# Sums of squares of the q and k heads on ScalarE's accumulators in a fused Mamba and local-attention kernel

## The chip, the cores and the metric

The kernel runs on one core of one Trainium2 chip. The metric is the device time of one execution in microseconds: the median of three runs is 2096.79 us (2093.9 to 2098.83).

## The reference

The input is a sequence of 4096 tokens with 256 features. It is normalized (layer norm without weights) and goes into two branches, whose results are added to the input. One branch is a Mamba block: a projection to 2 x 512 channels, a causal convolution over four tokens, a selective scan with 16 states per channel, a gate and an output projection. The other branch is two layers of local attention with eight heads of 64 features, each followed by a gated feed-forward part. The change concerns this step of the attention layer, which runs on every token, for q and for k:

```python
def l2norm(t):
    return t / jnp.clip(jnp.linalg.norm(t, axis=-1, keepdims=True), 1e-12)
...
q, k, v = jnp.split(h @ wqkv, 3, axis=-1)      # each 512 wide: 8 heads x 64
q = l2norm(q) * qs
k = l2norm(k) * ksc
q, k = rotary_xpos(q, k)                       # q * cos * scale + rotate_half(q) * sin * scale
```

So for each token and each of the 16 heads of q and k one sum of 64 squares is needed; its inverse root scales that head.

## The kernel before

The sequence is worked through in eight chunks of 512 tokens, each chunk in four windows of 128 tokens. With two layers there are eight attention windows `a` = 0 to 7 per chunk (`NA`), each with a q and a k part. Tokens lie on the 128 partitions, heads and features along the free dimension. Every engine has an instruction list written out by hand for one steady pass (`PE_ORDER`, `DVE_ORDER`, `ACT_ORDER`, `POOL_ORDER`, `SP_ORDER`), with lists for the first and the last pass; each list works on two neighbouring chunks at once (a `+` before an item is the later one). Engines take their items strictly in the listed order and wait for each other by semaphores, called signals in the code. The order of the items therefore decides what is late when one item grows: everything behind it on its engine.

Around the change, for each window and for q and for k:

- TensorE projects the window into one PSUM bank (`project`, L1381), 128 x 512.
- ScalarE squares the whole bank into the SBUF tile `sq` (`square`, L1017; items `q(a)` and `k(a)` of its list).
- VectorE (`rotate`, items `turn(q,a)` and `turn(k,a)`) sums `sq` by heads into eight columns of `ssum` (L820), then makes the rotary products out of the PSUM bank: the two sine halves into `rot` (L830, L831) and the cosine product into `sq`, over the squares (L834).
- GpSimd adds `sq` to `rot` by a DMA (`add_rotated`, L1248, items `rot`), and makes the inverse roots from `ssum` in two instructions (`scale_heads`, L1236 and L1239, items `turn`).
- ScalarE scales the eight heads of `rot`, one instruction each (`norm_heads`, L1036, items `turn`), and TensorE transposes them for the scores (`heads`, L1302 through `flip`).

The same three engines carry everything else. VectorE does the scan of the Mamba branch (L754, L761, L768), the row maxima of the scores (L840) and the products of the feed-forward part (L882). ScalarE makes the scan's decay factors (L934), the exponentials of the scores (L1061, which already use an accumulator for the row sums), the copies of PSUM banks (L1069, L1051, L1023, L1026, L1075, L1098), normalizes the rows before the feed-forward part (L964), copies these transposed (`hT`, L1082) and makes the gelu (L1093). A group of 8 instructions per window and part is thus nothing new on ScalarE: L1036 has that form.

Of the kernel before, what the change touches and what calls it, by code (L numbers as in the profile page):

```python
# [15 lines left out]
P = 128  # L16
# [13 lines left out]
HEADS, DH = 8, 64  # L30
# [254 lines left out]
def build(nc, io):  # L285
    f32, bf16 = mybir.dt.float32, mybir.dt.bfloat16
    ALU, ACT = mybir.AluOpType, mybir.ActivationFunctionType
    AX = mybir.AxisListType
    ctx = ExitStack()

    def sb(name, shape, dt=f32):
        return ctx.enter_context(nc.sbuf_tensor(name, shape, dt))
# [42 lines left out]
    x2T = sb("x2T", [P, FT, 1 + T])  # L335
    sq = sb("sq", [P, 2, HEADS * DH])
    rot = sb("rot", [P, 2, HEADS * DH])
    ssum = sb("ssum", [P, 2 * HEADS])
    rnorm = sb("rnorm", [P, 2 * HEADS])
    tabs = sb("tabs", [P, 4, DH])  # L340
# [42 lines left out]
    D16 = 16  # L383
# [16 lines left out]
    xn_ready = Signal("xn_ready", NW)  # L400
    x0_ready = Signal("x0_ready", NW)
    full = [ctx.enter_context(nc.semaphore(f"bank_full{b}")) for b in range(BANKS)]
    xnT_ready = Signal("xnT_ready", 2)
    halo_ready = Signal("halo_ready", 1)
    halo_saved = Signal("halo_saved", 1)
    xin_ready = Signal("xin_ready", NJ)
    xconv_ready = Signal("xconv_ready", NJ)
    xdbl_ready = Signal("xdbl_ready", 1)
    dt_crossed = Signal("dt_crossed", 2)
    dt_ready = Signal("dt_ready", NJ)  # L410
    u_ready = Signal("u_ready", NJ)
    dA_ready = Signal("dA_ready", UNITS)
# [3 lines left out]
    hC_ready = Signal("hC_ready", SUMS)  # L416
# [3 lines left out]
    silu_ready = Signal("silu_ready", NJ)  # L420
    skip_ready = Signal("skip_ready", NJ)
    gated = Signal("gated", NJ)
    branch_added = Signal("branch_added", 2)
# [1 line left out]
    x2T_carried = Signal("x2T_carried", 1)  # L425

    NA = LAYERS * NW
    sq_ready = Signal("sq_ready", 2 * NA)
    ssum_ready = Signal("ssum_ready", 2 * NA)
    ssum_clipped = Signal("ssum_clipped", 2 * NA)  # L430
    rnorm_ready = Signal("rnorm_ready", 2 * NA)
    tabs_ready = Signal("tabs_ready", NA)
    sine_ready = Signal("sine_ready", 2 * NA)
    rotary_ready = Signal("rotary_ready", 2 * NA)
    rot_added = [Signal(f"rot_added_{x}", D16 * NA, primed=0) for x in "qk"]
    normed = Signal("normed", 2 * HEADS * NA)
    v_ready = Signal("v_ready", NA)
    qT_ready = Signal("qT_ready", NA)
    kT_ready = Signal("kT_ready", NA)
    nmax_ready = Signal("nmax_ready", PAIRS * NA)  # L440
    probs_ready = Signal("probs_ready", HEADS * NA)
    pT_ready = Signal("pT_ready", PAIRS * NA)
    rinv_ready = Signal("rinv_ready", NA)
    o_done = Signal("o_done", PAIRS * NA)
    rb_ready = Signal("rb_ready", NA)
    oT_ready = Signal("oT_ready", NA)
    x1_ready = Signal("x1_ready", NA)

    NF = LAYERS * 2
    last_saved = Signal("last_saved", NF)  # L450
    stats2_ready = Signal("stats2_ready", 4 * NF)
    mv2_ready = Signal("mv2_ready", 2 * NF)
# [4 lines left out]
    hn_ready = Signal("hn_ready", 4 * NF)  # L457
    hT_ready = Signal("hT_ready", FT * NF)
    gelu_ready = Signal("gelu_ready", NH * NF)
    hid_ready = Signal("hid_ready", NH * NF)  # L460
    x2_ready = Signal("x2_ready", NF)
# [71 lines left out]
    def bank(it, name):  # L533
        return ring[at[it, name] % BANKS]
# [13 lines left out]
    def filled(it, name):  # L548

        if (it, name) not in at:  # L550
            return memory_set, N_SET
        n = at[it, name]
        return full[n % BANKS], n // BANKS + 1
# [24 lines left out]
    def prime(eng, signals):  # L578
        for s in signals:
            eng.sem_inc(s.sem, s.per_chunk)  # L580
# [141 lines left out]
    @block.vector  # L722
    def _(dve):
        prime(dve, [negated, negated2, stats_ready, mv_ready, u_ready, sine_ready, dBx_ready, h_ready,
                    hC_ready, gated, branch_added, ssum_ready, rotary_ready, nmax_ready, rinv_ready, oT_ready, stats2_ready, mv2_ready, hid_ready])
        dve.wait_ge(consts_loaded, N_CONST * D16)
        dve.wait_ge(memory_set, N_SET)
        dve.tensor_copy(mask[:, :, :], hb[:, 0:2, :]).then_inc(casts_done, 1)
# [12 lines left out]
        def stages(it):  # L741
# [22 lines left out]
            def hC(it, m):  # L764
                g, _, _ = unit(2 * m)
                dve.wait_ge(*h_ready.at(it, 2 * m + 2))
                slot, out = 2 * m % H_RING, 2 * m % DA_RING
                dve.tensor_tensor(dA[:, out:out + 2, :], hb[:, slot:slot + 2, :], bc[:, g % 2, :, 1, :],  # L768
                                  ALU.mult).then_inc(hC_ready.sem, 1)
# [44 lines left out]
            def rotate(name, a):  # L814

                i = "qk".index(name)
                n = 2 * a + i
                dve.wait_ge(*sq_ready.at(it, n + 1))
                dve.wait_ge(*rnorm_ready.at(it, n - 1))
                dve.tensor_reduce(ssum[:, i * HEADS:(i + 1) * HEADS], sq[:, i, :].rearrange("p (h d) -> p h d", d=DH),  # L820
                                  AX.X, ALU.add).then_inc(ssum_ready.sem, 1)
                src = bank(it, (name, a))[:, :].rearrange("p (h d) -> p h d", d=DH)
                cos = tabs[:, 2 * i:2 * i + 1, :].to_broadcast([P, HEADS, DH])
                lo = tabs[:, 2 * i + 1:2 * i + 2, 0:DH // 2].to_broadcast([P, HEADS, DH // 2])
                hi = tabs[:, 2 * i + 1:2 * i + 2, DH // 2:DH].to_broadcast([P, HEADS, DH // 2])
                out = rot[:, i, :].rearrange("p (h d) -> p h d", d=DH)
                dve.wait_ge(*tabs_ready.at(it, a + 1))
                dve.wait_ge(*filled(it, (name, a)))
                dve.wait_ge(*filled(it if a else it - 1, (name + "T", (a - 1) % NA)))
                dve.tensor_tensor(out[:, :, 0:DH // 2], src[:, :, DH // 2:DH], lo, ALU.mult)  # L830
                dve.tensor_tensor(out[:, :, DH // 2:DH], src[:, :, 0:DH // 2], hi, ALU.mult)\  # L831
                   .then_inc(sine_ready.sem, 1)
                dve.wait_ge(*ssum_ready.at(it, n + 1))
                dve.tensor_tensor(sq[:, i, :].rearrange("p (h d) -> p h d", d=DH), src, cos, ALU.mult)\  # L834
                   .then_inc(rotary_ready.sem, 1)

# [56 lines left out]
            def add_mamba(h):  # L893
# [4 lines left out]

            return {"norm": norm, "u": u, "scan": fill,
                    "turn": rotate, "m": row_max, "rinv": invert, "o": heads_out,  # L900
                    "stats": shifted_stats, "h": hidden,
                    "gate": gate, "branch": add_mamba}
# [5 lines left out]

    @block.scalar
    def _(act):  # L910
        prime(act, [x2_ready, x1_ready, dt_ready, xn_ready, x0_ready, hn_ready, skip_ready, normed, last_saved, xnT_ready, xin_ready, xconv_ready, xdbl_ready, dA_ready, silu_ready, sq_ready, v_ready, qT_ready, kT_ready, probs_ready,
                    pT_ready, rb_ready, hT_ready, gelu_ready, x2T_ready])
        act.wait_ge(consts_loaded, N_CONST * D16)
        act.wait_ge(memory_set, N_SET)
# [5 lines left out]
        def stages(it):  # L920
# [90 lines left out]

            def square(i, name, a):
                n = 2 * a + i
                if it or a:
                    act.wait_ge(*rot_added[i].at(it, D16 * a))
                act.wait_ge(*filled(it, (name, a)))
                act.activation(sq[:, i, :], bank(it, (name, a))[:, :], ACT.Square).then_inc(sq_ready.sem, 1)  # L1017

            def heads_out(a):
                l, w = divmod(a, NW)  # L1020
# [96 lines left out]
            def z_gate(j):  # L1117
# [4 lines left out]

            return {"xnT": xnT_out, "in": conv_input, "silu": silu, "xdbl": xdbl_out, "dt": softplus,
                    "q": lambda a: square(0, "q", a), "k": lambda a: square(1, "k", a),
                    "xn": xn_out, "start": start, "hn": normalize, "turn": norm_heads, "last": save_last, "heads": heads_out, "v": v_out, "e": exps, "pT": pT_out, "rb": rb_out, "skip": skip, "hT": hT_out,
                    "h": gelu, "x2T": x2T_out, "wo": add_attention, "w2": add_feed, "z": z_gate, "dA": fill}
# [520 lines left out]
```

## Time and profile before

| | |
|---|---|
| median of three runs | 2096.79 us (2093.9 to 2098.83) |
| span of the profiled execution, first to last instruction | 2098.5 us, 0.3 us below the longest of the three runs |
| mean granted TensorE clock, share of full speed | 0.981 |
| busy share TensorE, VectorE, ScalarE, GpSimd | 91%, 89%, 80%, 52% |
| period of the steady pass | 250.3 us (one wait of ScalarE for L1302, 4.91 us long, ends at 1088.33 and again at 1338.62 us) |

The page names the span as the only time of the profiled execution. Its timeline lists instructions with their start, their length and, in brackets, how long their engine had stood idle before them and which instruction ended that. The lengths of neighbouring instructions of one engine overlap: the time that an instruction takes from its engine is the distance from its start to the start of the next. Below this is called its step.

### The profile page before, as it was taken

The numbers are of one execution on the slowest core, as the hardware profiler recorded it, in microseconds if no ns is written. First come the engines' busy times: TensorE is split into PE (matmuls) and PEld (weight loads), VectorE is DVE, ScalarE is ACT, GpSimd is POOL, SyncE is SP. The second block draws the span as 40 slices with busy tenths as digits, with TensorE's granted clock in tenths as the row PEclk, the third lists the DMA queues.
The fourth block names the chain that finished last, engine by engine and source line by source line (L and its number), as shares of the span: only waits on it lengthen the run. The fifth ranks groups of instructions, "written<-read, shape, count | busy, mean of one in ns | idle before, by whom it ended". The sixth has DMA issues, their size and how long they took to land. (4 is left out here: it accounts for less than half of the span.)

```text
span 2098.5 us, 44037 instructions
## 1 busy us (share of the span) xinstructions
PE 1909.3 (91%) x14080; PEld 1332.5 (63%) x14080; DVE 1866.9 (89%) x2502; ACT 1674.6 (80%) x4124; POOL 1089.5 (52%) x1214
## 2 busy tenths in 40 slices
PE   6679899999999999999999999999999999998897
PEld 2465566766667666566666666676666766665566
DVE  2998999999999999999989999999999999998791
ACT  4867888878878887989779788887887888887772
POOL 3545464565545654555556455455554565555440
PEclk9999999999999999999999999999999999999999
DMA  4699899779897898879897889978989789788772
GB/s 156 175 228 201 193 242 231 176 180 254 199 232 183 198 249 191 225 190 239 202 223 177 214 220 234 222 181 196 239 193 251 170 194 256 169 208 227 196 145 51
DMA packets 131860, 425.52 MB, mean 203 GB/s; under 512 B 13584, under 2 KB 34832, under 8 KB 113072
## 3 DMA queue, kind: packets, MB, share of 16 engines
q0 software_dynamic: 64512, 184.58, 47.8%
q1 hardware_dynamic: 67120, 238.12, 34.1%
q8 instruction: 117, 1.92, 0.3%
q14 instruction: 111, 0.91, 0.1%
HBM read 241.76 MB, written 155.71 MB: 189 GB/s over the span
## 5 line engine op out<-in xcount | busy, mean ns | idle before, releaser
L761 DVE TENSOR_TENSOR_SCAN hb<-dA,state,hb 128x512 f32<-128x512 f32 x512 | 670.6, 1310 | 38.8 <-ACT dA L934 22.7
L1170 POOL DMA_DIRECT2D ysum<-dA x256 | 222.1, 877 | 376.3 <-DVE dA L768 347.3
L934 ACT ACTIVATE dA<-dt_sb,par 128x512 f32<-128x512 f32 x512 | 349.2, 730 | 15.3 <-DMA ysum<-dA 14.1
L754 DVE TENSOR_TENSOR hb<-u_sb,bc 128x1024 f32<-128x1024 f32 x256 | 315.2, 1231 | 24.9 <-POOL state L1154 11.5
L1154 POOL COPY state<-hb 128x2 f32<-128x2 f32 x256 | 206.4, 806 | 251.8 <-DVE hb L761 251.8
L768 DVE TENSOR_TENSOR dA<-hb,bc 128x1024 f32<-128x1024 f32 x256 | 312.4, 1220 | 0.0
L1496 PE MATMUL ring<-hT,w 128*128 128x256 f32 x1280 | 297.2, 389 | 7.1 <-ACT hT L1082 4.1
L1036 ACT ACTIVATE rot<-rot,rnorm 128x64 f32<-128x64 f32 x1024 | 256.4, 340 | 46.4 <-POOL rnorm L1239 44.8
L1496 PEld LDWEIGHTS ring<-hT,w 128*128 128x128 f32 x1280 | 244.1, 194 | 57.6 <-ACT hT L1082 17.5
L1239 POOL TENSOR_TENSOR rnorm<-rnorm,powers 128x8 f32<-128x8 f32 x128 | 266.6, 2083 | 23.5 <-POOL rnorm L1236 22.2
L1061 ACT ACTIVATE probs<-ring,nmax 128x256 f32<-128x256 f32 x512 | 235.0, 483 | 33.0 <-DVE nmax L840 31.8
L1248 POOL DMA_DIRECT2D rot<-sq x128 | 116.4, 918 | 194.9 <-DVE sq L834 175.4
L1381 PE MATMUL ring<-wqkv,xnT 128*128 128x512 f32 x384 | 193.3, 630 | 3.4 <-DVE sq L834 2.2
L1069 ACT ACTIVATE pT<-ring 128x512 f32<-128x512 f32 x256 | 147.3, 614 | 52.8 <-PE ring L1302 31.5
L1381 PE MATMUL ring<-wqkv,x2T 128*128 128x512 f32 x384 | 185.4, 612 | 3.1 <-ACT x2T L1113 2.5
L1302 PE MATMUL ring<-ident,probs 128*128 128x128 f32 x1024 | 147.8, 284 | 35.6 <-ACT probs L1061 32.5
L1515 PE MATMUL ring<-w,hid 128*128 128x256 f32 x768 | 176.5, 379 | 1.4 <-DVE hid L882 1.4
L840 DVE TENSOR_REDUCE nmax<-ring 128x2 f32<-128x512 f32 x256 | 161.7, 683 | 13.8 <-PE ring L1419 13.5
L1302 PEld LDWEIGHTS ring<-ident,probs 128*128 128x128 f32 x1024 | 116.9, 144 | 80.3 <-ACT probs L1061 50.4
L1515 PEld LDWEIGHTS ring<-w,hid 128*128 128x128 f32 x768 | 145.8, 190 | 21.6 <-DVE hid L882 1.8
L1440 PE MATMUL heads_out<-pT,V 128*64 128x128 f32 x2048 | 149.0, 281 | 4.2 <-ACT pT L1069 3.9
L1440 PEld LDWEIGHTS heads_out<-pT,V 128*64 128x64 f32 x2048 | 111.7, 137 | 61.9 <-issue 61.8
(122 smaller groups left out, 3500.4 us busy)
## 6 DMA issues: line engine op xcount, KB each, us to landing
bc<-bc_rows SPq DMA_DIRECT2D x128, 1024.0 KB, 6.0
ysum<-dA POOLq DMA_DIRECT2D x256, 512.0 KB, 7.4
rot<-sq POOLq DMA_DIRECT2D x128, 256.0 KB, 6.2
wqkv<-in_wqkv SPq DMA_DIRECT2D x48, 512.0 KB, 7.7
w<-in_w SPq DMA_DIRECT2D x16, 1408.0 KB, 11.2
w<-in_w SPq DMA_DIRECT2D x16, 896.0 KB, 10.8
tab<-in_tab SPq DMA_DIRECT2D x64, 128.0 KB, 8.9
wo<-in_wo SPq DMA_DIRECT2D x16, 512.0 KB, 9.7
```

What stands on the lines that cost most here:

```text
L754: dve.tensor_tensor(hb[:, slot:slot + 2, :], u_pair, bc[:, g % 2, :, 0, :], ALU.mult)\
L761: dve.tensor_tensor_scan(hb[:, k % H_RING, :], dA[:, k % DA_RING, :], hb[:, k % H_RING, :], state[:, k:k + 1], ALU.mult, ALU.add).then_inc ...
L768: dve.tensor_tensor(dA[:, out:out + 2, :], hb[:, slot:slot + 2, :], bc[:, g % 2, :, 1, :], ALU.mult).then_inc(hC_ready.sem, 1)
L934: act.activation(dA[:, k % DA_RING, :], dt_sb[:, j, :], ACT.Exp, scale=par[:, C_ALOG + n:C_ALOG + n + 1]).then_inc(dA_ready.sem, 1)
L1036: act.activation(rot[:, i, h * DH:(h + 1) * DH], rot[:, i, h * DH:(h + 1) * DH], ACT.Copy, scale=rnorm[:, i * HEADS + h:i * HEADS + h + 1] ...
L1061: act.activation(probs[:, g, odd, :], bank(it, ("s", a, p))[:, hh * 256:(hh + 1) * 256], ACT.Exp, bias=nmax[:, 2 * p + hh:2 * p + hh + 1], ...
L1239: pool.tensor_tensor(rnorm[:, part], rnorm[:, part], powers[:, part], ALU.pow).then_inc(rnorm_ready.sem, 1)
L1302: m = pe.transpose(bank(it, name)[:, b * P:(b + 1) * P], block_, ident[:, :])
L1381: m = pe.matmul(bank(it, name)[:, :], (x2T if l else xnT)[:, ft, off:off + WIN], wqkv[:, ft, i * 512:(i + 1) * 512], start=(ft == 0), stop ...
L1440: m = pe.matmul(obank[odd * DH:(odd + 1) * DH, g * WIN:(g + 1) * WIN], V[:, a // NW, s, h * DH:(h + 1) * DH], pT[:, g % 2, 2 * odd + s, :] ...
L1496: m = pe.matmul(out[:, part * 256:(part + 1) * 256], w1[:, ft, col:col + P], hT[:, ft, :], **edge)
L1515: m = pe.matmul(bank(it, ("w2", f))[:, v * D:(v + 1) * D], hid[:, i, toks], w2[:, i + v if last else i, :], start=False, stop=(i == NH - 1))
```

## The change

ScalarE no longer writes one 128 x 512 square into `sq`. It makes eight squares of 64 columns, one a head, into a new scratch tile `squares`, which nothing reads; each adds its row up in ScalarE's accumulator, which is stored to a column of `ssum`. VectorE's sum by heads and the signal `sq_ready` are gone, and `ssum_ready` is now given by ScalarE. Before its eight squares ScalarE waits for GpSimd to have read the `ssum` of the window before and for its own preceding sums. VectorE's rotary products wait for `ssum_ready` as before they waited for `sq_ready`, and for the DMA that has read `sq` in the window before, which ScalarE waited for until now. The instruction lists of the engines stay as they are.

```diff
             def square(i, name, a):
                 n = 2 * a + i
-                if it or a:
-                    act.wait_ge(*rot_added[i].at(it, D16 * a))
+                act.wait_ge(*ssum_clipped.at(it, n - 1))
+                act.wait_ge(*ssum_ready.at(it, n))
                 act.wait_ge(*filled(it, (name, a)))
-                act.activation(sq[:, i, :], bank(it, (name, a))[:, :], ACT.Square).then_inc(sq_ready.sem, 1)
+                for h in range(HEADS):
+                    part = slice(h * DH, (h + 1) * DH)
+                    m = act.activation(squares[:, part], bank(it, (name, a))[:, part], ACT.Square,
+                                       accum_out=ssum[:, i * HEADS + h:i * HEADS + h + 1])
+                m.then_inc(ssum_ready.sem, 1)
...
             def rotate(name, a):
                 i = "qk".index(name)
                 n = 2 * a + i
-                dve.wait_ge(*sq_ready.at(it, n + 1))
-                dve.wait_ge(*rnorm_ready.at(it, n - 1))
-                dve.tensor_reduce(ssum[:, i * HEADS:(i + 1) * HEADS], sq[:, i, :].rearrange("p (h d) -> p h d", d=DH),
-                                  AX.X, ALU.add).then_inc(ssum_ready.sem, 1)
+                dve.wait_ge(*ssum_ready.at(it, n + 1))
+                if it or a:
+                    dve.wait_ge(*rot_added[i].at(it, D16 * a))
...
-                dve.wait_ge(*ssum_ready.at(it, n + 1))
                 dve.tensor_tensor(sq[:, i, :].rearrange("p (h d) -> p h d", d=DH), src, cos, ALU.mult)\
                    .then_inc(rotary_ready.sem, 1)
```

## Rows read from the trace of the kernel before

**Rows 1.** The page: busy time, share of the span, instructions of each engine.

```profile
PE 1909.3 (91%) x14080; PEld 1332.5 (63%) x14080; DVE 1866.9 (89%) x2502; ACT 1674.6 (80%) x4124; POOL 1089.5 (52%) x1214
```

**Rows 2.** Busy time of each engine in five 50 us stretches, 1088 to 1338, summed.

```profile
sum 250.00, PE 235.30 PEld 164.25 DVE 232.94 ACT 208.61 POOL 135.90; mean PE 47.06 PEld 32.85 DVE 46.59 ACT 41.72 POOL 27.18
```

**Rows 3.** Waits, whole span: waiting line, releaser: total us, times, longest.

```profile
PE ring L1302 <- ACT probs L1061: 32.5, 39, 5.9
PE ring L1302 <- ACT hn L964: 28.7, 24, 5.1
PE ring L1381 <- DVE sq L834: 2.5, 7, 0.4
DVE ssum L820 <- ACT sq L1017: 41.9, 26, 11.3
POOL rnorm L1239 <- POOL rnorm L1236: 22.2, 121, 0.2
```

**Rows 4.** ScalarE's timeline: start, length, engine, line, operation, count, idle before.

```profile
1301.69 0.37 ACT L1098 ACTIVATE X<-ring 128x256 f32<-128x256 f32 x1
1301.96 0.72 ACT L934 ACTIVATE dA<-dt_sb,par 128x512 f32<-128x512 f32 x1
...
1304.46 3.92 ACT L1036 ACTIVATE rot<-rot,rnorm 128x64 f32<-128x64 f32 x16
...
1312.79 0.60 ACT L1017 ACTIVATE sq<-ring 128x512 f32<-128x512 f32 x1
1313.27 1.03 ACT L1082 ACTIVATE hT<-ring,par 128x256 f32<-128x256 f32 x2
...
1315.06 0.52 ACT L1061 ACTIVATE probs<-ring,nmax 128x256 f32<-128x256 f32 x1
1315.42 0.25 ACT L1061 ACTIVATION_READ_ACCUMULATOR probs<-ring,nmax 128x1 f32 x1
1315.51 0.52 ACT L1061 ACTIVATE probs<-ring,nmax 128x256 f32<-128x256 f32 x1
```

**Rows 5.** VectorE's timeline, items turn(q,5) and turn(k,5).

```profile
1200.90 0.69 DVE L820 TENSOR_REDUCE ssum<-sq 128x8 f32<-128x512 f32 x1 [1.07 <-ACT sq L1017]
1201.50 0.41 DVE L830 TENSOR_TENSOR rot<-ring,tabs 128x256 f32<-128x256 f32 x1
...
1202.83 0.69 DVE L820 TENSOR_REDUCE ssum<-sq 128x8 f32<-128x512 f32 x1
```

**Rows 6.** ScalarE's timeline, the square k(5) and the gelu behind it.

```profile
1202.20 0.60 ACT L1017 ACTIVATE sq<-ring 128x512 f32<-128x512 f32 x1
...
1210.24 0.86 ACT L1093 ACTIVATE hn<-ring,par 128x256 f32<-128x256 f32 x2 [2.04 <-DVE hid L882]
```

**Rows 7.** ScalarE's timeline: waits that stand behind squares.

```profile
1124.02 2.02 ACT L1036 ACTIVATE rot<-rot,rnorm 128x64 f32<-128x64 f32 x8 [0.96 <-POOL rnorm L1239]
...
1185.34 0.39 ACT L1098 ACTIVATE X<-ring 128x256 f32<-128x256 f32 x1 [3.12 <-PE ring L1465]
...
1247.84 2.02 ACT L1036 ACTIVATE rot<-rot,rnorm 128x64 f32<-128x64 f32 x8 [0.71 <-POOL rnorm L1239]
1250.73 2.02 ACT L1036 ACTIVATE rot<-rot,rnorm 128x64 f32<-128x64 f32 x8 [0.88 <-POOL rnorm L1239]
...
1259.35 0.49 ACT L964 ACTIVATE hn<-X,shift,rstd 128x128 f32<-128x128 f32 x1 [1.82 <-POOL shift L1260]
...
1261.72 0.56 ACT L1082 ACTIVATE hT<-ring,par 128x256 f32<-128x256 f32 x1 [0.32 <-PE ring L1302]
...
1291.49 0.47 ACT L1061 ACTIVATE probs<-ring,nmax 128x256 f32<-128x256 f32 x1 [1.67 <-DVE nmax L840]
```

**Rows 8.** TensorE's timeline: two of its waits.

```profile
1142.94 0.63 PE L1302 MATMUL ring<-ident,hn 128*128 128x128 f32 x4 [0.52 <-ACT hn L964]
...
1253.07 0.49 PE L1477 MATMUL ring<-X,down 128*128 128x128 f32 x2 [1.28 <-ACT X L1098]
```

**Rows 9.** VectorE's timeline, item turn(k,1) of the next chunk.

```profile
1325.97 0.69 DVE L820 TENSOR_REDUCE ssum<-sq 128x8 f32<-128x512 f32 x1 [0.19 <-ACT sq L1017]
```

More of the change, by code:

```diff
@@ L337, in build @@
     rot = sb("rot", [P, 2, HEADS * DH])
+    squares = sb("squares", [P, HEADS * DH])
     ssum = sb("ssum", [P, 2 * HEADS])
@@ L427, in build @@
     NA = LAYERS * NW
-    sq_ready = Signal("sq_ready", 2 * NA)
     ssum_ready = Signal("ssum_ready", 2 * NA)
@@ L724, in _ @@
         prime(dve, [negated, negated2, stats_ready, mv_ready, u_ready, sine_ready, dBx_ready, h_ready,
-                    hC_ready, gated, branch_added, ssum_ready, rotary_ready, nmax_ready, rinv_ready, oT_ready, stats2_ready, mv2_ready, hid_ready])
+                    hC_ready, gated, branch_added, rotary_ready, nmax_ready, rinv_ready, oT_ready, stats2_ready, mv2_ready, hid_ready])
         dve.wait_ge(consts_loaded, N_CONST * D16)
@@ L910, in _ @@
     def _(act):
-        prime(act, [x2_ready, x1_ready, dt_ready, xn_ready, x0_ready, hn_ready, skip_ready, normed, last_saved, xnT_ready, xin_ready, xconv_ready, xdbl_ready, dA_ready, silu_ready, sq_ready, v_ready, qT_ready, kT_ready, probs_ready,
+        prime(act, [x2_ready, x1_ready, dt_ready, xn_ready, x0_ready, hn_ready, skip_ready, normed, last_saved, xnT_ready, xin_ready, xconv_ready, xdbl_ready, dA_ready, silu_ready, ssum_ready, v_ready, qT_ready, kT_ready, probs_ready,
                     pT_ready, rb_ready, hT_ready, gelu_ready, x2T_ready])
```

## The prediction

> **What bounds the kernel now.** I read the engines' busy shares first, then a steady chunk by stretches, then the waits, then the timelines around the squares. No engine has much room: TensorE 91%, VectorE 89%, ScalarE 80% of the span [rows 1]; over 250 us of the steady pass (its period is 250.3) TensorE works 235.3, VectorE 232.9, ScalarE 208.6 us [rows 2]. So TensorE idles some 15 us a chunk, VectorE 17, ScalarE 41. The waits tell who sets the pace within this: what TensorE waits for is mostly ScalarE (32.5 us for its exponentials, 28.7 for its normalized rows), hardly VectorE (2.5 us in the row of the q, k and v projections) [rows 3]. ScalarE is therefore no engine with 20% to give away: it stands in the loop TensorE - ScalarE - VectorE - GpSimd - ScalarE - TensorE, and its order is fixed.
>
> **The change, part by part.**
>
> ScalarE loses 128 squares of 512 columns (8 chunks x 8 windows x q and k). A step is the distance between two starts. That square's step is 1313.27 - 1312.79 = 0.48 us [rows 4].
>
> ScalarE gains 1024 squares of 64 columns and 1024 accumulator reads. The read exists in the trace: its step is 1315.51 - 1315.42 = 0.09 us [rows 4], and it moves one column whatever was summed. A plain 64-column instruction from PSUM does not, so I bound it. A copy of 256 columns from PSUM has a step of 1301.96 - 1301.69 = 0.27 us; against the 512-column 0.48 this is 0.21 us for 256 columns, or 0.06 us fixed and 0.05 us for 64 columns: 0.11 us. From above: the scaled heads have 64 columns but take a per-partition scale and read SBUF, 16 of them in 3.92 us, a step of 0.24 us. From below: the fixed part alone, 0.05 us. With the read, a head costs 0.14, 0.20 or 0.33 us, a window's q or k 8 of these: 1.12, 1.60 or 2.64 us in place of 0.48. I take 0.20, since the 512 and 256 column rows are the same kind of operation (PSUM, no operand by partition), so +1.12 us for each of the 128; the bounds are +0.64 and +2.16. In all ScalarE gets 143 us more work (82 to 276), 17.9 us a chunk: 208.6 + 17.9 = 226.5 of 250.3.
>
> At this point a rule of the Trainium skill asks for more. ScalarE: Activation LUTs, section What ACT_TABLE_LOAD costs, gives an ACTIVATE without pointer operands 186 ns plus 0.833 ns a column, with about 93 ns of overlap between neighbours. The trace has a step of 0.48 us for 512 columns, where that gives 0.52. For 64 columns the rule makes it 0.146 us, an estimate; with the read of the trace 0.24 us a head, +1.41 us a square instead of +1.12. Worked through the walk below, that is +76 instead of +54 us.
>
> VectorE loses 128 sums by heads, a step of 1201.50 - 1200.90 = 0.60 us [rows 5], 77 us in all, 9.6 a chunk. But its item still waits for ScalarE. In 26 of the 128 cases it already waits for the square, 41.9 us [rows 3], and in others it comes just behind it: the k(5) square ends at 1202.80, the sum starts at 1202.83 [rows 5, 6]. There the item now begins 1.12 us later and is 0.60 us shorter: it ends 0.5 us later, not earlier. Where two squares follow closely, both lengthen before the second item: 2 x 1.12 - 0.60 = 1.6 us later. VectorE gains its 0.60 us only where it comes well after ScalarE.
>
> New waits. ScalarE's wait for GpSimd to have read the old sums never ends last: ScalarE's own scaling of that window stands ahead of the square in each list and needs the result. Its wait for its own previous sums can only bite where q and k stand side by side, as q(4) k(4) and q(2) k(2); the nearest row is GpSimd's wait for itself, 22.2 us in 121 times, 0.18 us [rows 3]. Twice a chunk that is 3 us in 8 chunks at most, and in both places ScalarE waits for others soon after, so nothing; behind it stand a copy for the convolution and a gate. VectorE's wait for the DMA that read `sq` a window ago is long over, as ScalarE's scaling waited for the same DMA. GpSimd's inverse roots get their sums from ScalarE and no longer from VectorE's queue; where VectorE was tight they get them 1.12 - 0.60 = 0.5 us later, elsewhere earlier. Nothing on SP moves; no DMA is added.
>
> **The walk through a steady chunk.** For each pair I ask which wait behind it absorbs the delay.
> - q(2) k(2), near 1105: ScalarE's scaling of the heads behind them waits for GpSimd, the last time 0.96 us at 1124.02 [rows 7], and TensorE waits for that scaling, not for the squares. I take nothing; up to 2.2 - 1.0 = 1.2 us could be left.
> - q(3) k(3), 1131 to 1139: ScalarE then works without a gap until TensorE waits for its normalized rows at 1142.94 [rows 8]. 2 x 1.12 = +2.2.
> - q(4) k(4), 1175: a wait of 3.12 us for TensorE follows on ScalarE [rows 7]. Nothing.
> - q(5) k(5): VectorE is 1.6 late, and at 1210.24 ScalarE waits for VectorE's products [rows 6]. +1.6.
> - q(6) k(6): ScalarE is 2.2 late and has 0.71 + 0.88 us of waits [rows 7] before TensorE waits for its copy at 1253.07 [rows 8]. +0.6.
> - q(7) k(7): the 1.82 us wait at 1259.35 [rows 7] hides the first; the second delays `hT`, which has 0.32 us [rows 7]. +0.8.
> - q(0) k(0), near 1290: a wait of 1.67 us for VectorE's row maxima stands between the two on ScalarE [rows 7], and the exponentials behind the second are followed by waits for TensorE. Nothing; 1.1 at most.
> - q(1) k(1): VectorE already waits at 1325.97 [rows 9], then works without a gap into the next chunk, where GpSimd's inverse roots, the scaled heads and TensorE hang on it. +1.6.
>
> Sum 6.8 us a chunk, of 17.9 added; 8 chunks, the first and the last taken as the others: +54 us. The profiled span of 2098.5 us becomes 2153; it lies 1.7 us above the median of the runs, so I forecast 2151 us. With a head at 0.14 us the same walk has 1.3, 0.7, 0, 0.3 and 0.7, 3.0 a chunk: +24. With 0.33 it has 4.3, 3.7, 2.7, 1.8 and 3.7, 16.2 a chunk: +130. The forecast's own range, for a price near 0.20 and a walk wrong by a third, is 2120 to 2190.
>
> **Rivals.**
>
> *VectorE sets the pace, and the time falls.* For it speaks VectorE's 93% in the steady chunk, and that every row maximum, and so every exponential, stands behind its items. The 102 turns that do not wait for a square would each gain 0.60 us, 61 us; with half of these on the path the time is 2097 - 31 = 2066 us. It holds where ScalarE's idle time (424 us of the span) takes up the longer squares. It decides for this from the point where a square grows by less than the 0.60 us that VectorE saves, or where VectorE lags the square by more than the difference of 0.52. Against it: rows 5 and 9, where VectorE is right behind the square.
>
> *ScalarE becomes the bound.* If a head costs 0.33 us, because a small instruction and its accumulator read do not overlap, ScalarE needs 208.6 + 16 x 2.16 = 243 us a chunk, more than any other engine, and the walk gives +130: 2227 us. For it speaks the scaled heads' row; against it, that this row has a scale by partition.
>
> *It is hidden.* VectorE's savings and ScalarE's added delay cancel within each chunk: 2097 us. For it speaks ScalarE's idle time again, against it the four places of the walk where no wait stands between.
>
> The change does what it says: the instructions are named one by one, and the accumulator form is already used for the exponentials.
>
> **How the numbers follow.** The forecast 0.57, ScalarE as the bound 0.16, VectorE's gain 0.19, hidden 0.08. A difference under 0.2%, about 4 us, cannot be told from no change. So slower 0.73, same 0.08, faster 0.19. The range for 8 in 10 reaches from 2080, which takes in the weak part of VectorE's gain, to 2215, short of the dearest price.
>
> **What would show it.** Right: the 64-column squares with a step near 0.11 and a read near 0.09 us; ScalarE's busy time up by 100 us or more; VectorE's down by some 77 us; VectorE's wait for the squares well above 41.9 us; TensorE's waits for the exponentials and normalized rows longer. Wrong: VectorE's wait for the squares not longer, or TensorE's waits for ScalarE unchanged. A head near 0.33 us would make the price wrong and the mechanism right; an unchanged price with a gain would show VectorE as what bounds.

## The result and the profile after

The changed kernel takes 2171.09 us (median of four runs, 2170.04 to 2172.51) against 2097.81 us: a ratio of 1.0335, with a 95% interval of 1.0312 to 1.0357. It is slower by 70 to 73 us; the forecast was 54 us, with a range that holds the measured time. The span of its profiled execution is 2168.2 us, 69.7 more than before: TensorE idles 54.4 us longer (2168.2 - 1924.6 against 2098.5 - 1909.3) and works 15.3 us longer.

The page of the changed kernel, busy time of each engine, its share of the span, instructions (before in [rows 1]):

```profile
PE 1924.6 (89%) x14080; PEld 1347.2 (62%) x14080; DVE 1797.3 (83%) x2374; ACT 1818.1 (84%) x6044; POOL 1077.5 (50%) x1214
```

ScalarE works 143.5 us more, VectorE 69.6 us less, and no engine is as full as TensorE was before. One engine is relieved, and yet the kernel gets slower: the shares alone would not tell that.

ScalarE's timeline of the changed kernel at q(2) and k(2) (columns as in [rows 4]):

```profile
1145.98 0.22 ACT L1017 ACTIVATE squares<-ring 128x64 f32<-128x64 f32 x1
1146.09 0.20 ACT L1017 ACTIVATION_READ_ACCUMULATOR squares<-ring 128x1 f32 x1
1146.18 0.23 ACT L1017 ACTIVATE squares<-ring 128x64 f32<-128x64 f32 x1
...
1147.36 0.28 ACT L1017 ACTIVATE squares<-ring 128x64 f32<-128x64 f32 x1
1147.46 0.26 ACT L1017 ACTIVATION_READ_ACCUMULATOR squares<-ring 128x1 f32 x1
1147.81 0.22 ACT L1017 ACTIVATE squares<-ring 128x64 f32<-128x64 f32 x1
...
1149.40 0.65 ACT L1123 ACTIVATE sz<-ring 128x512 f32<-128x512 f32 x1
```

Read the distances of the starts: a square takes 1146.09 - 1145.98 = 0.11 us, a read 0.09, a head 0.20, as worked out from the rows of wider instructions. The eight of k(2) take 1149.40 - 1147.81 = 1.59 us. The estimate from the Trainium skill's figures (ScalarE: Activation LUTs, What ACT_TABLE_LOAD costs), 0.24 us a head, is too high here; the trace decides. The lengths in the second column, 0.22 and 0.20, overlap; added up they would make a head twice as dear.

VectorE's waits of the changed kernel, whole span (waiting line, releaser: total us, times, longest):

```profile
DVE rot L829 <- ACT squares L1017: 129.8, 92, 10.9
DVE hid L880 <- ACT hn L1095: 45.4, 55, 8.9
DVE hb L761 <- ACT dA L932: 36.6, 41, 3.0
```

The first row answers to 41.9 us in 26 times of [rows 3]: VectorE now waits for the squares in 92 of 128 turns. This wait grew by 87.9 us, which is more than the 69.6 us of work that VectorE saves.

TensorE's waits of the changed kernel:

```profile
PE ring L1304 <- ACT probs L1063: 43.1, 55, 4.6
PE ring L1304 <- ACT hn L962: 27.2, 24, 5.1
...
PE ring L1498 <- ACT hT L1084: 17.5, 16, 1.9
...
PE ring L1452 <- ACT probs L1063: 14.3, 6, 2.4
...
PE ring L1404 <- ACT V L1053: 6.6, 6, 1.4
```

The wait for the exponentials grew from 32.5 to 43.1 us [rows 3]; that for the normalized rows did not grow (28.7, now 27.2); that for `hT` grew from 4.1 to 17.5. The last two rows are new but for 0.2 us of the last. In the experiments the larger of them, 14.3 us, costs next to nothing when its cause is put in alone. The smaller, 6.6 us, is a wait that the prediction did not have; it comes in one run with a loss and in another without.

A steady chunk of the changed kernel lasts 1387.39 - 1127.88 = 259.5 us (the starts at which ScalarE's long wait for TensorE ends, as in the table ahead of the prediction). Busy time over 259 us of it, summed (before in [rows 2]):

```profile
sum 259.00, PE 236.33 PEld 165.84 DVE 223.84 ACT 226.35 POOL 135.44; mean PE 39.39 PEld 27.64 DVE 37.31 ACT 37.72 POOL 22.57
```

ScalarE's 226.35 us are the forecast 226.5. The chunk grew by 9.2 us, not by 6.8.

### The profile page after: what moved, and what is told of

Same layout as the page of the kernel before. It is cut to its first block and busy times, and to the rows that moved or that the text cites. A ratio compares the mean times of both kernels' runs of the same rounds, so it can differ in the third digit from the quotient of the medians.

```text
span 2168.2 us, 45830 instructions
## 1 busy us (share of the span) xinstructions
PE 1924.6 (89%) x14080; PEld 1347.2 (62%) x14080; DVE 1797.3 (83%) x2374; ACT 1818.1 (84%) x6044; POOL 1077.5 (50%) x1214
## 5 line engine op out<-in xcount | busy, mean ns | idle before, releaser
L1156 POOL COPY state<-hb 128x2 f32<-128x2 f32 x256 | 200.1, 782 | 279.2 <-DVE hb L761 279.2
L1498 PE MATMUL ring<-hT,w 128*128 128x256 f32 x1280 | 297.6, 389 | 20.2 <-ACT hT L1084 17.5
L1498 PEld LDWEIGHTS ring<-hT,w 128*128 128x128 f32 x1280 | 245.0, 194 | 69.4 <-ACT hT L1084 27.2
L1241 POOL TENSOR_TENSOR rnorm<-rnorm,powers 128x8 f32<-128x8 f32 x128 | 258.2, 2017 | 23.5 <-POOL rnorm L1238 22.9
L1017 ACT ACTIVATE squares<-ring 128x64 f32<-128x64 f32 x1024 | 213.5, 253 | 29.9 <-PE ring L1383 28.3
L1017 ACT ACTIVATION_READ_ACCUMULATOR squares<-ring 128x1 f32 x1024 | 210.4, 239 | 0.2
L1304 PE MATMUL ring<-ident,probs 128*128 128x128 f32 x1024 | 155.0, 292 | 46.3 <-ACT probs L1063 43.1
L838 DVE TENSOR_REDUCE nmax<-ring 128x2 f32<-128x512 f32 x256 | 161.8, 682 | 23.8 <-PE ring L1421 23.7
L1304 PEld LDWEIGHTS ring<-ident,probs 128*128 128x128 f32 x1024 | 121.3, 148 | 95.2 <-ACT probs L1063 64.0
L829 DVE TENSOR_TENSOR rot<-ring,tabs 128x256 f32<-128x256 f32 x128 | 54.1, 423 | 129.8 <-ACT squares L1017 129.8
```

The source lines that it names most:

```text
L1017: m = act.activation(squares[:, part], bank(it, (name, a))[:, part], ACT.Square, accum_out=ssum[:, i * HEADS + h:i * HEADS + h + 1])
L1241: pool.tensor_tensor(rnorm[:, part], rnorm[:, part], powers[:, part], ALU.pow).then_inc(rnorm_ready.sem, 1)
L1304: m = pe.transpose(bank(it, name)[:, b * P:(b + 1) * P], block_, ident[:, :])
L1498: m = pe.matmul(out[:, part * 256:(part + 1) * 256], w1[:, ft, col:col + P], hT[:, ft, :], **edge)
```

## The experiments

All keep the instruction lists of the kernel before. The theory is that of the prediction: ScalarE's time is paid where nothing behind the square on ScalarE, or behind the item on VectorE, waits for something else; VectorE's saving pays little, as its item stands right behind the square. The rivals: VectorE's time counts in full; or ScalarE's time costs alike wherever it stands.

**The two halves of the change, one at a time.**

```diff
 # e1_wide_square, against the changed kernel
-                for h in range(HEADS):
-                    ...
+                act.activation(squares[:, :], bank(it, (name, a))[:, :], ACT.Square,
+                               accum_out=ssum[:, i * HEADS:i * HEADS + 1]).then_inc(ssum_ready.sem, 1)
```

> The changed kernel with one square of 512 columns and one accumulator read in place of eight (all squares of a row are summed into the first head's column, the other columns hold a constant, so the heads are not normalized as the reference does). ScalarE is then only 0.09 us a square dearer than before, VectorE still lacks its 0.60 us sum by heads. Theory of the prediction (ScalarE's longer squares cost, VectorE's saving pays a little because it stands right behind the square): 2070 to 2092 us. Rival 1, VectorE's time is worth nothing: 2095 to 2105. Rival 2, VectorE's 77 us count nearly in full and the changed kernel lost twice as much on ScalarE: 2020 to 2050.

Measured: 0.9924 of the kernel before (0.9902 to 0.9945), 2079 us. VectorE's sum by heads is gone, and ScalarE is busy 1682.3 us, 7.7 more than before: 16 us faster. So VectorE's 77 us are worth about a fifth of their length, neither nothing nor all; a little more if the 7.7 us cost something.

```diff
 # e2_both, against the changed kernel
+                dve.tensor_reduce(spare[:, i * HEADS:(i + 1) * HEADS], sq[:, i, :].rearrange("p (h d) -> p h d", d=DH),
+                                  AX.X, ALU.add).then_inc(spare_ready.sem, 1)
```

> The changed kernel with a sum by heads put back on VectorE in its old place (it sums the tile of the cosine products into a spare tile that nothing reads). ScalarE is as long as in the changed kernel, VectorE as long as before. Theory of the prediction: 2180 to 2205 us, that is the changed kernel's 2171 plus a part of the 77 us. Rival 1, VectorE's time is worth nothing: 2168 to 2176. Rival 2, VectorE's 77 us count nearly in full: 2230 to 2250.

Measured: 1.0445 (1.0429 to 1.0461), 2190 us. Against the kernel before, it is ScalarE that has more to do here, by 142.7 us of busy time (GpSimd's sums and the wait for the DMA have also moved, as in the changed kernel), and the time grows by 93 us: two thirds. The four kernels nearly add up: ScalarE's part +4.45%, VectorE's -0.76%, together +3.7%; measured +3.35%. Read against the changed kernel, VectorE's sums are worth 19 us (2190 - 2171), a quarter.

**The new form in some windows only.** In these kernels both forms stand side by side, chosen by window:

```diff
 # against the changed kernel; acc_order holds the q and k parts in the new form
+                if n in sum_order:
+                    ...
+                    act.activation(sq[:, i, :], bank(it, (name, a))[:, :], ACT.Square).then_inc(sq_ready.sem, 1)
+                    return
 ...
+                if n in acc_order:
+                    dve.wait_ge(*summed(it, n))
+                    ...
+                else:
+                    dve.wait_ge(*sq_ready.at(it, sum_order.index(n) + 1))
+                    ...
```

The "offsets of the two traces" in the expectations are a second reading of the result, made before these runs: the same landmark (a wait of TensorE, say) is looked up in a steady chunk before and after, and the growth of its distance from the chunk's start is put down to the window just passed.

> Windows 0, 2 and 4 of each chunk in the new form (48 of 128 squares), the others as before. The walk of the prediction has no cost at all in these: 2092 to 2102 us. The offsets of the two traces (the changed kernel is 1.7 us later after q(0) k(0), 0.5 after q(2) k(2), -0.4 after q(4) k(4)) give 1.8 us a chunk: 2108 to 2116. If the cost is a matter of ScalarE's time alone, spread evenly: 6/16 of 73 us, 2120 to 2130.

Measured: 1.0039 (1.0017 to 1.0061), 8 us. Not nothing, as the walk has it, and far from an even share.

> Windows 1, 3, 5, 6 and 7 of each chunk in the new form (80 of 128 squares), the others as before. The walk of the prediction has all of its cost here: if only its sizes were too small, 2165 to 2175 us (all 73). The offsets of the two traces give about 7.4 us a chunk: 2152 to 2162. Spread evenly: 10/16 of 73 us, 2138 to 2148.

Measured: 1.0302 (1.0279 to 1.0326), 63 us. The two sets add up to the whole change (0.39 + 3.02 = 3.41% against 3.35%). So the walk put the cost into the right windows, but for 8 us. The time itself, 2160 us, lies where the offsets had it; the single windows below tell the two readings apart.

> Only window 6 of each chunk in the new form (16 of 128 squares). Walk of the prediction: 0.6 us a chunk, 2097 + 5 = 2102 us. Offsets of the two traces: 2.6 us a chunk, because TensorE's spreading of the inverse row sums (the one behind the exponentials of window 5) waits 2.4 us where it did not wait before: 2115 to 2121 us, with that wait in the trace. Spread evenly: 9 us, 2106.

Measured: 1.0012 (0.9997 to 1.0026), 2.5 us, no difference that this can tell from none. The walk (5 us) holds, the offsets (21 us) fall. The new wait is there all the same; TensorE's waits in this run (L1478 is the spreading of the inverse row sums, L1452 in the changed kernel):

```profile
PE ring L1330 <- ACT hn L982: 23.8, 24, 5.1
...
PE ring L1478 <- ACT probs L1089: 14.2, 6, 2.4
...
PE ring L1505 <- ACT X L1126: 9.2, 19, 0.6
```

The wait of 14.2 us is hardly paid for: TensorE idles 191.5 us in all (2099.9 - 1908.4) against 189.2 before. The waits that follow it got shorter, for the normalized rows 23.8 us against 28.7 [rows 3], and the copy that TensorE waited 1.28 us for at 1253.07 [rows 8] is now waited for 0.6 us at most. Much of the new wait only comes earlier, in place of waits that stood behind it.

> Only window 3 of each chunk in the new form. Walk of the prediction: 2.2 us a chunk, 2097 + 18 = 2115 us. Offsets of the two traces: 0.8 us a chunk, 2102 to 2106. Spread evenly: 2106.

Measured: 1.0063 (1.0044 to 1.0082), 13 us. This lies between the walk's 18 and the offsets' 5 to 9; its interval, 9 to 17 us, leaves the walk's figure out and only touches the offsets'.

> Only window 0 of each chunk in the new form. Walk of the prediction: nothing, 2097 us. Offsets of the two traces: 1.7 us a chunk, 2108 to 2113. Spread evenly: 2106.

Measured: 1.0049 (1.003 to 1.0068), 10 us where the walk has nothing; here the offsets are right. The traces name a wait. ScalarE and TensorE of this run around q(0), first ScalarE:

```profile
1295.03 0.22 ACT L1043 ACTIVATE squares<-ring 128x64 f32<-128x64 f32 x1 [0.40 <-PE ring L1409]
...
1296.41 0.27 ACT L1043 ACTIVATE squares<-ring 128x64 f32<-128x64 f32 x1
...
1296.61 0.65 ACT L1079 ACTIVATE V<-ring 128x512 f32<-128x512 f32 x1
1297.87 0.47 ACT L1089 ACTIVATE probs<-ring,nmax 128x256 f32<-128x256 f32 x1 [0.61 <-DVE nmax L858]
...
1300.61 0.22 ACT L1043 ACTIVATE squares<-ring 128x64 f32<-128x64 f32 x1 [0.81 <-PE ring L1409]
...
1345.98 0.60 ACT L1097 ACTIVATE pT<-ring 128x512 f32<-128x512 f32 x1 [4.92 <-PE ring L1330]
```

TensorE of the same run:

```profile
1295.66 0.82 PE L1447 MATMUL ring<-kT,qT 64*64 64x192 f32 x16
1297.51 0.41 PE L1430 MATMUL ring<-mask,identb 64*64 64x512 bf16 x4 [1.03 <-ACT V L1079]
```

And the same points in the kernel before, ScalarE and TensorE:

```profile
1288.63 0.60 ACT L1017 ACTIVATE sq<-ring 128x512 f32<-128x512 f32 x1 [0.38 <-PE ring L1381]
1289.22 0.60 ACT L1051 ACTIVATE V<-ring 128x512 f32<-128x512 f32 x1
...
1338.62 0.60 ACT L1069 ACTIVATE pT<-ring 128x512 f32<-128x512 f32 x1 [4.91 <-PE ring L1302]
...
1290.08 0.41 PE L1402 MATMUL ring<-mask,identb 64*64 64x512 bf16 x4
```

Behind the q(0) square stands the copy of `v(7)`, which frees a PSUM bank. The second half of the scores of window 7 goes into that bank. Before, the copy ended at 1289.82 and TensorE came at 1290.08: 0.26 us of room. With eight squares ahead of it the copy ends at 1297.26, and TensorE has stood for 1.03 us.

The 1.67 us wait of ScalarE for the row maxima, with which the prediction covered this square [rows 7], did its part: it shrank to 0.61 us, and the exponentials behind it start 2.84 us after the square does, before 2.86. But the copy of `v(7)` stands ahead of that wait, so the cover does not reach it. TensorE comes a microsecond late to everything behind the scores, the projection of k(0) first: ScalarE waits 0.81 us for it at 1300.61 and then has eight squares again. TensorE's row of the wait for the bank, whole span:

```profile
PE ring L1430 <- ACT V L1079: 6.5, 6, 1.4
```

In the kernel before this wait comes once, with 0.2 us; in the changed kernel it has 6.6 us. That does not make it the 10 us: the next run has the same wait.

> The new form only where VectorE comes 1.9 us or more behind the square and ScalarE has a wait near it: q(0), q(4), k(4) and q(7) of each chunk (32 of 128 squares), so that VectorE saves its 0.60 us and ScalarE's 1.1 us are covered. Theory of the prediction: faster than before, by up to 4 x 0.6 x 8 = 19 us if all of it counts, 5 us at the quarter that VectorE's time was worth in the run with one wide square: 2078 to 2094. If ScalarE's time costs wherever it stands (93 us for 128 squares, two thirds): slower, 2105 to 2115.

Measured: 0.9988 (0.9973 to 1.0004). A quarter of the squares in the new form, some 35 us more work on ScalarE, and no time lost; that ScalarE's time costs wherever it stands is out. One of the four places is q(0), and its new wait is here in full:

```profile
PE ring L1430 <- ACT V L1079: 6.6, 6, 1.4
```

Two rows of ScalarE in this run, the first of the q(0) squares and the end of its long wait for TensorE:

```profile
1284.85 0.22 ACT L1043 ACTIVATE squares<-ring 128x64 f32<-128x64 f32 x1 [0.40 <-PE ring L1409]
...
1335.24 0.60 ACT L1097 ACTIVATE pT<-ring 128x512 f32<-128x512 f32 x1 [4.91 <-PE ring L1330]
```

From the one to the other pass 50.39 us here, 50.95 with the whole of window 0 in the new form, 49.99 before (in the other four steady chunks 50.39 to 50.63, 50.95 to 50.96, 49.98 to 49.99). So of the 0.96 us a chunk that window 0 costs up to this point, 7.7 us in eight chunks, q(0) and its late bank bring 0.40; the rest comes only with the longer square of k(0), which then starts late as well. The 5 us or more that VectorE's saving was to give here are not shown: the interval reaches from 6 us faster to 1 slower. No version that beats the kernel before came out of this.

> Only window 5 of each chunk in the new form. Walk of the prediction: 1.6 us a chunk, 13 us over the kernel before. Offsets of the two traces: 1.4 us a chunk, 11 us. Both: ratio 1.004 to 1.008. If its delay is absorbed by the same waits that hid window 6: below 1.002.

Measured: 1.0075 (1.0051 to 1.01), 16 us, as the walk has it or a little more.

> Windows 5 and 6 in the new form. If delays add up place by place: the time of window 5 alone plus 2.5 us (window 6 alone). If the waits that hide window 6 are used up by the delay of window 5 (slack is shared): window 5 plus 10 us or more, up to the 2.6 us a chunk that the offsets of the two traces show for window 6, that is plus 21 us.

Measured: 1.0108 (1.0082 to 1.0134). Windows 5 and 6 alone sum to 0.87%, together they give 1.08%, 4 us more; the intervals do not separate the two answers. That window 6 costs 21 us once window 5 is late is excluded.

> Only window 1 of each chunk in the new form. Walk of the prediction: 1.6 us a chunk, 13 us, ratio 1.006. Offsets of the two traces: 1.2 to 2.3 us a chunk, 9 to 18 us. If VectorE's lateness is hidden behind the 4.9 us for which ScalarE waits for TensorE: below 1.002.

Measured: 1.0069 (1.0046 to 1.0093), 14 us: the 4.9 us that ScalarE waits there do not hide it. In the trace this wait shrinks to 3.76 us (at 1356.33), but behind it ScalarE waits 2.78 us for GpSimd's inverse roots (at 1360.69), where it waited 1.63 us before (at 1341.82). That fits the prediction, in which VectorE carries the delay past.

> Only window 7 of each chunk in the new form. Walk of the prediction: 0.8 us a chunk, 6 us, ratio 1.003. Offsets of the two traces: 0.3 us a chunk, 1.001. If the single windows 0 to 7 add up to the 73 us of the whole change, windows 1, 5 and 7 together have to give some 48 us; if they give clearly less, the rest is interaction.

Measured: 1.0019 (0.9998 to 1.004), 4 us; the walk has 6. TensorE's row for `hT`, to which the walk sent this delay:

```profile
PE ring L1524 <- ACT hT L1110: 9.1, 10, 1.7
```

Before it has 4.1 us in 4 times. The six new waits add 5.0 us, 0.83 each, where the walk has 0.8 a chunk.

## Why the prediction was right, and where it was short

The windows one by one, microseconds of the whole execution (the ratio's excess times 2097):

| window | 0 | 1 | 2 and 4 | 3 | 5 | 6 | 7 | sum |
|---|---|---|---|---|---|---|---|---|
| walk of the prediction | 0 | 13 | 0 | 18 | 13 | 5 | 6 | 55 |
| measured alone | 10 | 14 | -2 (0, 2, 4 less 0; within its error of none) | 13 | 16 | 2.5 | 4 | 58 |

- *The price of a head* was right: 0.20 us, from the steps of a 512 and a 256 column copy and of one accumulator read.
- *VectorE's item* behaved as said: it ends later where it stood right behind the square. Its wait for the squares grew from 41.9 to 129.8 us, and its busy time fell by 69.6 us.
- *The walk* found most of the places. Each window that it charged was late alone, though for 6 and 7 the interval still holds no difference. Window 3 gave less than charged; for the others the charge lies within the interval.
- *Its miss* is window 0: nothing was charged, 1.1 us a chunk at most, and 10 us were measured. The step "a wait of 1.67 us for VectorE's row maxima stands between" looked at what stands behind the wait and not at what stands ahead of it. The copy of `v(7)` stands ahead, and frees the bank that the scores take; the trace of the kernel before shows 0.26 us of room there. From TensorE's late scores the delay reaches k(0), which the prediction took to be covered.
- *Luck* has a part in the sum: that the walk's 55 us come so near the 58 of the windows is due to window 3, which gave 5 us less, as well as to window 0, which gave 10 more.
- *A term that the prediction does not have* is TensorE's own speed. TensorE works 15.3 us longer for the same 14080 instructions, at a granted clock of 0.972 instead of 0.981. In the 49 runs of the kernel before that were made beside the experiments, time and clock go together: from 2089.96 us at 0.988 to 2112.05 us at 0.976, along a straight line some 1.5 us for each 0.001. By this estimate some 13 of the 73 us come with the lower clock. Whether the clock causes them, or falls because TensorE waits more, no run separates.
- *The rest* is not settled. The whole change costs 3.35%, windows 1, 3, 5, 6 and 7 together 3.02%, each alone they sum to 2.38%. The difference of 0.64% (13 us) has an interval of about 0.52% from the six intervals, so it is probably real. One cause would be places that share a wait as cover, which the walk counts for each; between windows 5 and 6 only 0.21% of this was seen, less than its own error. The other is the clock: the runs with all five windows had 0.976 where the kernel before had 0.982 beside them, 10 us by the same estimate, while those of the single windows lie within 0.0015 of theirs. Neither was isolated.
- *One sign of the prediction was wrong*: TensorE's total wait for the normalized rows was to grow, and stayed (28.7 to 27.2 us), though window 3, whose delay was said to arrive there, cost 13 us alone. A late chain does not have to show as a longer wait at the place where it arrives.
- *The rivals.* VectorE's time is worth 16 us when little is added on ScalarE, half of the 31 us of the first rival, and it never outweighs 93 us. ScalarE did not become the bound; it is busy 84%. The rival that the two cancel holds only in the four places of `e8_covered_places`.
- *A slip of the sum*: the lower bound of a head takes a fixed part of 0.05 us where the line before it has 0.06. Only the lower bound of the price hangs on it, by 0.08 us a square.

Not tried: putting `v(7)` ahead of q(0) in ScalarE's list. It should take the wait for the bank away; how much of the 10 us comes back with it is open. Also not tried is letting VectorE go ahead without waiting for the squares: both engines would then read one PSUM bank at once.

## What to carry to other kernels

Work moved from one engine to another in a fixed order is worth what the instructions right behind it on both engines have in room, so lay the two timelines side by side place by place; here an engine at 80% paid two thirds of what it got, and an engine at 89% gave back a fifth of what it lost. When a wait is used as cover, look at what stands between the delayed work and that wait, bank releases included: it passes the delay on to another engine, though the wait behind it does its part. And a new wait in the trace after is no cost until the change is made at that place alone: 14.2 us of one came with a loss of 2.5 us, within its error of none, while the same 6.5 us of another came with a loss of 10 in one run and with none in the next.

## What the runs showed of the hardware

An accumulator read of ScalarE takes a step of 0.09 us whether 256 or 64 columns were summed (1315.51 - 1315.42 before, 1146.18 - 1146.09 after). Two ScalarE groups tied by a semaphore of ScalarE itself stand further apart than the 0.18 us that the prediction took from GpSimd's row: 1147.81 - (1147.36 + 0.20) = 0.25 us in the changed kernel at q(2) and k(2). Windows 2 and 4, where this happens, show no loss.
